# Second attention layer: the product with the values whole in front of the interleaved projection, instead of half in front and half behind

## The edit

In quads 2, 5, 6, 7, 8 and 9, TensorE issues all of `l1_pv(n - 1)` in front of the wait for the copy of unit 4n and of the projection, where half of its blocks stood in front and the rest behind. Quad 0 has no product, and the quads without a projection issue it whole before and after. No instruction other than TensorE's order changes; the semaphore that reports the product as done is raised in front of the projection too.

```diff
-            def l1_pv(n, part=None):
+            def l1_pv(n):
...
-                half = len(blocks) // 2
-                for t, cols, j in blocks if part is None else blocks[half:] if part else blocks[:half]:
+                for t, cols, j in blocks:
...
-                if part != 0:
-                    last.then_inc(s1_pv, 1)
+                last.then_inc(s1_pv, 1)
...
                 if n in (0, 2, 5, 6, 7, 8, 9):
 
                     if n > 0:
-                        l1_pv(n - 1, 0)
+                        l1_pv(n - 1)
                     pe.wait_ge(s1_pT[0], 2 * n + 1)
                     if n == 0:
                         l1_values(3)
...
                         own_up(0, n - 8)
-                    if n > 0:
-                        l1_pv(n - 1, 1)
                     l1_transposes(4 * n + 3)
```

More of the change, by code:

```diff
@@ L946, in l1_transposes @@
                 last.then_inc(s1_t[u % 2], 1)
-            def l1_pv(n, part=None):
+            def l1_pv(n):
                 (c, tiles), k = scored(n), out_of(n)
[L951 to L957, removed]
+                for i in range(2):
+                    pe.wait_ge(s1_pT[i], 2 * n + 2)
+                if tiles[0] != 3:
+                    pe.wait_ge(s1_v, TT if n else 2)
+                    after(pe, s1_out, k - 1)
+                    after(pe, s1_recipT, k)
                 blocks = [(t, cols, j) for t, cols in parts_of(4 * n) for j in range(t + 1)]
-                half = len(blocks) // 2
-                for t, cols, j in blocks if part is None else blocks[half:] if part else blocks[:half]:
+                for t, cols, j in blocks:
                     at = cols.start + j * P
```

## The computation

```python
x = layernorm(x + L0_attn(x));  x = layernorm(x + L0_ffn(x))
# L1_attn
q, k, v = split(x @ w_attn + b_attn)              # 32 heads of 16
scores = einsum('bqhd,bkhd->bhqk', q, k) / 16 + slope[h] * (key_pos - query_pos)
attn = softmax(where(key_pos <= query_pos, scores, -inf))
out = einsum('bhqk,bkhd->bqhd', attn, v) @ w_proj + b_proj
x = layernorm(x + out)
# L1_ffn: silu(x @ w1 + b1) * (x @ w2 + b2) @ w3 + b3
x = layernorm(x + L1_ffn(x))
```

## Baseline

| | |
|---|---|
| time, median of 3 | 514.65 us (514.23 to 515.54) |
| the profiled execution's own time | 513.59 us |
| its span on the slowest core | 511.8 us |
| spans of the 8 cores | 509.0 to 511.8 us |
| TensorE busy (matmul) | 488.0 us, 95% |
| VectorE busy | 414.5 us, 81% |
| ScalarE busy | 296.6 us, 58% |
| GpSimd busy | 338.4 us, 66% |
| granted TensorE clock | 0.994 to 0.998 |
| share of TensorE in the chain that ended last | 76% |
| product with the values (L963) on TensorE | 320 instructions, 269 to 297 ns each, from 422.9 to 484.8 us |

### Profiler output for the unedited kernel

One profiled execution on the slowest core, in us unless ns is written; L12 is line 12 of the kernel. 1 busy time (PEld: TensorE's weight loads), 2 busy tenths in 40 slices (PEclk: granted clock), 3 DMA queues, 4 the chain that ended last, 5 costly groups with the idle time before them and its releaser, 6 DMA issues.

```text
span 511.8 us, 9657 instructions; the slowest of 8 cores (509.0 to 511.8 us)
## 1 busy us (share of the span) xinstructions
PE 488.0 (95%) x3298; PEld 419.0 (82%) x3298; DVE 414.5 (81%) x879; ACT 296.6 (58%) x813; POOL 338.4 (66%) x502
## 2 busy tenths in 40 slices
PE   9899899999999999999999999999999999889893
PEld 8788788888888988888888888888998977666672
DVE  2769989979979988987987996868968688875775
ACT  3468667666766766657666766641312487777600
POOL 0669999998998983991970990798955867235110
PEclk9999999999999999999999999999999999999998
DMA  7345131323213221221220121124031322001001
GB/s 147 116 137 201 43 123 63 104 83 84 81 63 104 85 85 37 83 80 46 83 71 12 50 75 43 41 84 135 11 121 66 103 84 84 3 2 44 1 1 41
DMA packets 13009, 37.36 MB, mean 73 GB/s; under 512 B 1824, under 2 KB 2080, under 8 KB 12832
## 3 DMA queue, kind: packets, MB, share of 16 engines
q1 hardware_dynamic: 12960, 36.73, 22.7%
HBM read 36.20 MB, written 0.52 MB: 72 GB/s over the span
## 4 chain that ended last, share of the span: by engine, by line
PE 76%; DVE 10%; ACT 5%; issue 3%; DMA 2%; POOL 2%; SPq 1%; DVEq 0%; ACTq 0%; POOLq 0%
PE bank L573 22%; PE bank L575 21%; PE bank L574 21%; PE bank L944 2%; PE bank L739 2%; DMA stage<-in_w_kv 2%; ACT probs L1330 2%; PE bank L932 1%; PE bank L963 1%; DVE probs L1772 1%; PE bank L1024 1%; DVE work L1782 1%; POOL wq_l L440 1%; DVE pT_hl L1479 1%; PE bank L747 1%
## 5 line engine op out<-in xcount | busy, mean ns | idle before, releaser
L440 POOL TENSOR_TENSOR wo_l<-stage,wo_h 128x256 fp32r<-128x256 f32 x96 | 84.4, 880 | 7.7
L438 POOL CAST wq_h<-stage 128x256 fp32r<-128x256 f32 x92 | 48.6, 528 | 61.5 <-PE bank L575 51.3
L440 POOL TENSOR_TENSOR wq_l<-stage,wq_h 128x256 fp32r<-128x256 f32 x92 | 78.1, 849 | 7.4
L1148 ACT ACTIVATE work<-bank 64x512 f32<-64x512 f32 (+3 forms) x113 | 63.8, 569 | 23.8 <-PE bank L575 15.2
L573 PE MATMUL bank<-xT_h,wq_h 128*128 128x512 f32 (+1 forms) x200 | 72.2, 361 | 3.7 <-POOL wq_l L440 1.6
L575 PE MATMUL bank<-xT_h,wq_l 128*128 128x512 f32 (+1 forms) x200 | 70.5, 352 | 0.0
L574 PE MATMUL bank<-xT_l,wq_h 128*128 128x512 f32 (+1 forms) x200 | 70.3, 352 | 0.0
L573 PE MATMUL bank<-wo_h,aT_hl 128*128 128x512 f32 x152 | 60.8, 400 | 1.8 <-DVE aT_hl L1479 1.0
L438 POOL CAST wo_h<-stage 128x256 fp32r<-128x256 f32 x96 | 58.0, 605 | 2.8 <-PE bank L575 2.8
L575 PE MATMUL bank<-wo_h,aT_hl 128*128 128x512 f32 x152 | 59.4, 391 | 0.0
L574 PE MATMUL bank<-wo_l,aT_hl 128*128 128x512 f32 x152 | 59.4, 391 | 0.0
(11 more groups left out here) (168 smaller groups left out, 1426.8 us busy)
## 6 DMA issues: line engine op xcount, KB each, us to landing
stage<-in_w_o SPq DMA_DIRECT2D x16, 512.0 KB, 3.6
stage<-in_w_q SPq DMA_DIRECT2D x14, 512.0 KB, 3.6
stage<-in_w_kv SPq DMA_DIRECT2D x16, 256.0 KB, 2.6
stage<-in_w_down SPq DMA_DIRECT2D x4, 512.0 KB, 3.6
probs<-in_xT SPq DMA_DIRECT2D x4, 256.0 KB, 5.5
stage<-in_w_q SPq DMA_DIRECT2D x4, 256.0 KB, 8.7
xn<-in_x SPq DMA_DIRECT2D x1, 1024.0 KB, 7.6
stage<-in_w_up0a SPq DMA_DIRECT2D x2, 512.0 KB, 4.0
```

The lines of the kernel that those rows point to most:

```text
L438: nc.gpsimd.tensor_copy(w_h[key][:, piece], raw).then_inc(s_high, 1)
L440: last = nc.gpsimd.tensor_tensor(w_l[key][:, piece], raw, word(w_h[key][:, piece]), ALU.subtract)
L1148: return nc.scalar.activation(dst, src, ACT.Copy)
```

## A guess before measuring

TensorE was taken to bound most of the quads, otherwise mostly waiting for T[0] behind the projection. Terms 0.5 + 0.3 + 0.45 - 0.25 - 0.1 gave +0.9 us, so 515.6 us, range 514.3 to 516.8.

## On the chip

Run time stayed within half a per cent, up by 0.25%.

The changed kernel took 515.92 us (median of 20 runs, 514.39 to 517.33) against 514.43 us of the kernel before (median of 20). Runs in a second, slower state of the chip, here two of those 20 at 571 and 575 us, stay out of every ratio and mean. The ratio is 1.0025, 95% interval 1.0014 to 1.0035: 1.3 us slower, between 0.7 and 1.8.

The account below looks back on a forecast made before the run.

Parts of the forecast that it names:

- quad 8: VectorE's addition, ending 467.77, moves 0.58 us to 468.35; the second three transposes had begun at 467.9: about +0.45 us.
- the three costs: Forecast growth in quads 6, 2 and 8 from the later projection: 0.5, 0.3 and 0.45 us.
- the savings: About 0.25 us back in quad 5, and 0.1 us from one switch between shapes less there and in quad 9.
- The common term: The rear half of the product, moved ahead of each projection: 0.58 us of issue, from 466.89 to 467.47.
- quad 6: ScalarE evicted at once after the last key matmul, 453.69 after 453.66; a projection 0.58 us later costs about 0.5.
- quad 2: ScalarE was busy with exponentials and began its eviction only at 430.74, so the cost was taken as 0.3 us.
- Quad 7: The transposed x waits behind exponentials on ScalarE, with slack to spare: 0 us.
- Quad 9: Reciprocal transposes serve as cover: 0 us, besides its part of the 0.1 us saved by one switch between shapes less.
- a switch less: In quads 5 and 9, one switch between shapes less on TensorE gives 0.1 us back.
- quad 5: The whole product covers the 0.3 us wait for the projection's input: about 0.25 us back, plus part of the switch saving.
- The strongest way to the other side: In quads 2, 6 and 8 on the slowest core, ScalarE's exponentials time the evictions; only savings remain, 514.2 us.

## Review

### Why the prediction was right

The prediction added up to 0.9 us slower. Measured were 1.3 us by the ratio of the timed runs (0.7 to 1.8), and 0.97 us by the turns of TensorE's loop on eight cores. A turn is the stretch from the first score product of one quad to that of the next.

**The main cause.** The attention runs in twelve groups of four units, the quads. In six of them the rear part of the product with the values (16 instructions) had stood behind the projection, a piece of other work that these quads carry. There it covered the projection's eviction from a PSUM bank that TensorE needs next. Put in front, it makes the projection end 0.42 to 0.45 us later in the turn, and the eviction with it, except where the evicting engine was late anyway. The turns of quads 2, 6 and 8 grew by 0.21, 0.43 and 0.44 us, 1.08 in sum. With the half-and-half order put back in these three quads alone, they took 7.74, 7.81 and 6.66 us, as in the kernel before (7.73, 7.81, 6.65), and the stretch of ten turns 60.28 us against its 60.38; with the order changed in these three alone, the stretch took 61.47 us, 1.09 more, and the kernel 1.0024 times the time before (interval 1.0004 to 1.0044). The mean span of all cores in the timed runs says the same: 510.97 us for the kernel before, 510.96 with the order put back in the three quads, 512.18 with the order changed in these three alone. So the loss belongs to these three quads, and a product in one piece, or one reported earlier, costs nothing as such: in quads 5, 7 and 9 together it gave 0.10 us back.

**That TensorE waits there, and isn't busy.** Three more transposes behind the projection of each of these quads left the turns of the changed kernel as they were (7.94, 8.25, 7.08 us). In the kernel before they were free in quads 2 and 6 but cost 0.31 us in quad 8. The prediction had the waits of quads 2 and 6 right, which were there before the change; in quad 8 it counted on cover that wasn't there (below).

**The terms, one by one**, as the growth of each quad's turn in us:

| quad | forecast | measured |
|---|---|---|
| 2 | +0.3 | +0.21 |
| 6 | +0.5 | +0.43 |
| 8 | +0.45 | +0.44 |
| 7 | 0 | 0 |
| 5 | -0.25, and part of -0.1 | -0.20 |
| 9 | rest of -0.1 | +0.09 |

The table's sum is closer than its terms: the three costs were forecast 0.17 us too high in all, and the savings 0.24 us too high, and the two errors offset each other. That part of its closeness is luck.

The common term was too large: the prediction took the rear half as 0.58 us, from its start to the next group's start where it stood alone. Joined to the front half it adds only 0.43: the whole of 32 instructions in quad 6 took 1.01 us from start to start (451.79 to 452.80), and its front half of 16 had taken 0.58 (449.94 to 450.52). The other 0.15 is what a part costs for standing alone. In quad 2, 0.27 us was free because ScalarE was at its exponentials, so 0.43 - 0.27 = 0.16 was to be expected; the turn grew by 0.21, of which 0.03 us is a longer eviction (0.84 us against 0.81).

Quad 8 came out at 0.44 against 0.45 by luck. The prediction moved the end of VectorE's addition by 0.58 us and took off 0.13, since it estimated that the transposes which need the bank had begun at 467.9, and the addition ended at 467.77. They had begun at 467.85, 0.08 us behind the addition's end, and after a wait for it they start 0.06 us behind (470.49 to 470.55): 0.02 of cover and not 0.13. The addition came 0.45 us later in the turn (it ended 6.10 us into it before and 6.55 after), and nearly all of that was lost. A shift taken too large and cover taken too large cancelled.

Quad 7 kept its time for the reason given: ScalarE evicts the transposed x only behind exponentials, 3.59 us into the turn in both kernels, and TensorE's transposes had been done 0.82 us ahead of that, 0.39 after the change.

Quad 9 went the other way than forecast. Its transposes of the reciprocals were to cover VectorE's addition; they fell just short. In the changed kernel the addition ended at 477.32 us and the transposes behind it began at 477.38, 0.51 us after the reciprocals' (476.87); before, with no wait, the distance was 0.22 us (474.42 to 474.64). The step that failed is "0, and a switch less": the cover left there was counted as enough without being subtracted. The addition ended 5.85 us into the turn before and 6.30 after, and the transposes could have begun at about 6.1, an estimate from the 0.22 us behind the reciprocals'; the wait took what the shorter product had saved, and the transposes behind it took 0.06 us more up to the next score products (0.59 against 0.53).

In quad 5 the gain came, a little smaller than forecast. TensorE's 0.31 us wait for GpSimd's part of the projection's input was filled by the second half; a new wait of 0.20 us for VectorE's residual opened behind the projection, which the forecast didn't have.

The strongest way to the other side, that ScalarE's exponentials and not the projection's end time the evictions, was true in part in quad 2 alone. (With only the savings left, its terms give 514.3 us and not the 514.2 it names.) In quad 6 ScalarE now stood idle for 0.45 us ahead of its eviction.

**What the waits overstate.** TensorE's wait in quad 6 grew by 0.73 us (0.86 to 1.59), its turn by 0.43. The other 0.3 us is that the engine came to the wait earlier: it began to wait 6.47 us into the turn before and 6.17 after, since the rear part was gone from behind the projection. In quad 7 a wait grew from 0.9 to 1.2 us while the turn kept its 5.62. A growing wait shows where to look for a loss; the time between two fixed points of the loop is its size.

The remaining 0.3 us between the turns' 0.97 and the 1.3 of the timed runs isn't assigned. It is within their interval, and the time at which a core enters this stretch scattered by more than 2 us. The mean core span, which averages over that scatter, grew by 1.10 us (510.97 to 512.07, interval 0.8 to 1.4; the 510.97 is from the runs of the kernel before that were taken beside the experiments).

**A page beside it.** The Trainium skill, "TensorE: Matmul & The Clock Gate", section "Step-by-step: what each phase is for", says that a stream of matmuls hides each one's drain behind the next, while a lone one can't. The trace agrees in kind: a product instruction is recorded at 273 ns, but 16 of them joined to others add 430 ns, 27 ns each. How much of that overlap is the drain, no run here separates.

### What to carry to other kernels

Work that is independent of a bank covers most right behind the group whose eviction the engine waits for next; here that was worth 0.21 to 0.44 us a quad in three quads of six. Moving it in front of that group delays the group's end by all of its stream time, 0.43 us here. What comes free is the time by which the evicting engine was late anyway: 0.27 us in quad 2, and the whole delay in quad 7, where ScalarE was 0.82 us late. Before such work is moved, subtract at each place: the end of the eviction against the moment at which the engine would need the bank, with the price per item in a stream and not from the duration of a lone group. Where waits stand on both sides of one projection, as in quad 5 (0.31 us ahead of it, 0.20 us behind it), put the filler at the larger one, and choose quad by quad.

### What the runs showed of the hardware

- Three 128x128 float32 transposes cost 0.31 to 0.33 us in a stream, 0.11 us each, though a group of three is recorded at 0.49 to 0.55 us.
- In the kernels with the whole product in front of the keys of quad 6, TensorE's granted clock fell to half, 1.2 of 2.4 GHz, on two of 24 profiled cores, for 3.4 us of turn 7, beginning about 1.3 us after the end of the long wait of quad 6. On core 5 of the changed kernel that turn took 6.89 us, where the others took 5.62; on one core of the kernel with the order changed in quads 2, 6 and 8 alone it took 6.37. In the three kernels with the shorter wait (0.5 to 0.9 us) no core of 24 shows it; between 31 and 500 us of the span, no core of the six kernels has any other such fall. Core 5 of the changed kernel, by stretches: start and end, length, busy time of TensorE, its weight loads, VectorE, ScalarE and GpSimd, then TensorE's granted clock and the DMA engines' share and rate:

```profile
452.00:455.00 3.00, 1.41 (x12) 1.05 (x10) 1.78 (x7) 1.46 (x5) 2.00 (x4) 1.00 0.00 0
...
456.00:457.00 1.00, 1.00 (x6) 1.00 (x6) 0.97 (x6) 0.08 (x1) 0.42 (x2) 0.50 0.00 0
...
460.00:463.00 3.00, 2.10 (x22) 1.29 (x20) 1.29 (x2) 2.28 (x6) 2.84 (x6) 1.00 0.51 139
```

TensorE had been busy for 1.41 of the 3 us up to 455 and for all of the next, in which the clock fell, and it came back to full clock within the same turn. Neither core was the slowest of its execution, and the other 22, with waits of 1.3 to 1.6 us in quad 6, kept their clock, so it isn't a part of the result shown here. Why only these two fell stays open, and so does whether the longer wait is the cause.
